# A recommendation tower on one core: the first slot reordered, loads released singly, a VectorE wait at each unit, and two second layers moved behind the last gram

## What was changed

In the first slot TensorE does its first share of picks ahead of the second group of transposes, and one group of tile 1 instead of two ahead of the pair transposes of tile 0; ScalarE's order follows. SyncE releases the weight loads one after another, each behind a sign of progress of TensorE. VectorE waits, before each onehot unit but the first, until the unit before it is complete. In the last slot, layer 2 of tile 13 moves behind the last gram, that of tile 14 is done in two halves around the first transpose of the packed pairs, in another bank, and the relus of tile 14 and the third layer of tile 13 move behind the gram too.

```diff
--- before.py
+++ after.py
@@ -250,6 +250,7 @@
         pre1 = pb("pre1", [P, M1, P])
         pairs_ps = small[0:CHUNK, 0:CHUNKS * P].rearrange("p (c s) -> p c s", c=CHUNKS)
         pre2 = small[:, 0:H2]
+        late_pre2 = pre1[:, 0:H2 // P, :].rearrange("p m s -> p (m s)")
         pre1_bank = pre1[:, :, :].rearrange("p m s -> p (m s)")
 
         halves = [[bank[0:ROWS_PER_PART, s * WIDE:(s + 1) * WIDE] for s in range(2)]
@@ -303,7 +304,12 @@
         WEIGHT_DMAS = 4
         LAST = TILES - 1
 
-        EARLY_GROUPS = 2
+        EARLY_GROUPS = 1
+
+        def pre2_of(t):
+
+
+            return late_pre2 if t == LAST - 1 else pre2
 
         def by_batch(v):
 
@@ -399,14 +405,18 @@
 
             sp.wait_ge(turned_full, 5)
             load_table(FIRST_TABLES)
+            load_ids(FIRST_COUPLES + 2)
+            sp.wait_ge(gram_full, 1)
             sp.dma_start(w1d2, w1_dense.rearrange("(a p) n -> p a n", a=2)).then_inc(w1d_landed, 16)
-            load_ids(FIRST_COUPLES + 2)
+            sp.wait_ge(turned_full, FIRST_GROUP[1] + 1)
             sp.dma_start(w1p[:, :, :], w1_pairs.rearrange("(c p) n -> p c n", c=CHUNKS)).then_inc(w1p_landed, 16)
-            sp.dma_start(w2s[:, :, :], w2.rearrange("(c p) n -> p c n", p=P)).then_inc(weights_landed, 16)
+            sp.wait_ge(turned_full, FIRST_GROUP[1] + 2)
             with nc.allow_non_contiguous_dma(reason="a few hundred words, once"):
                 sp.dma_start(b1s[:, :], b1.rearrange("(c p) -> p c", p=P)).then_inc(weights_landed, 16)
             sp.dma_start(b2s[:, :], on_all(b2)).then_inc(weights_landed, 16)
             sp.dma_start(w3s[:, :], on_all(w3.rearrange("n o -> (n o)"))).then_inc(weights_landed, 16)
+            sp.wait_ge(turned_full, FIRST_GROUP[1] + 3)
+            sp.dma_start(w2s[:, :, :], w2.rearrange("(c p) n -> p c n", p=P)).then_inc(weights_landed, 16)
             asked = FIRST_COUPLES + IDS_BUFFERS
             for t in range(TILES):
                 if 1 < t + 1 < TILES:
@@ -517,15 +527,15 @@
                 act.wait_ge(zeroed, 1)
                 keep_ended(0, GAP_Z)
                 keep_turned(0, 0)
-                keep_turned(0, 1)
                 split_first(3)
                 keep_ended(0, GAP_A)
+                keep_turned(0, 1)
                 split_first(4)
                 keep_turned(0, 2)
                 split_first(5)
+                keep_ended(0, GAP_B)
                 for i in range(SMALL_TABLES, FIRST_TABLES):
                     split_first(i)
-                keep_ended(0, GAP_B)
                 keep_turned(0, 3)
                 keep_ended(0, GAP_C)
                 for g in range(4, len(groups_of(0))):
@@ -565,11 +575,10 @@
                 keep_turned(t, 0)
                 keep_turned(t, 1)
                 keep_ended(t, GAP_A, GAP_B)
-                keep_turned(t, 2)
-                relu_h1(t - 1)
-                for g in range(3, len(groups_of(t))):
+                for g in range(2, len(groups_of(t))):
                     keep_turned(t, g)
                 keep_gram(act, nc.scalar.copy, t, ACT_QUADRANTS, gram_kept_act)
+                relu_h1(t - 1)
 
                 act.wait_ge(dots_ready, t + 1)
                 by_vec = packed[:, :].rearrange("p (v k) -> p v k", k=SHIFTS)
@@ -622,6 +631,9 @@
                     k = COUPLE_AT[r, i // 2] - FIRST_COUPLES
                     dve.wait_ge(ids_landed[k % IDS_BUFFERS], 16 * (k // IDS_BUFFERS + 1))
                     spread = idb[k % IDS_BUFFERS][0:ROWS_PER_PART, i % 2, :]
+
+                if u > 0:
+                    dve.wait_ge(onehot_ready, u)
                 if u >= UNIT_BUFFERS:
                     dve.wait_ge(onehot_used, u - UNIT_BUFFERS + 1)
                 half = PARTS_OF[i] // 2
@@ -650,7 +662,7 @@
                 dve.wait_ge(pre2_full, t + 1)
                 if t > 0:
                     dve.wait_ge(y_ready, t)
-                nc.vector.tensor_tensor(z2, pre2, b2s[:, :], ALU.add).then_inc(z2_ready, 1)
+                nc.vector.tensor_tensor(z2, pre2_of(t), b2s[:, :], ALU.add).then_inc(z2_ready, 1)
                 dve.wait_ge(z2_ready, t + 1)
                 nc.vector.scalar_tensor_tensor(weighted, z2, 0.0, w3s[:, :], ALU.max, ALU.mult,
                                                accum_out=y[:, t:t + 1]).then_inc(y_ready, 1)
@@ -688,8 +700,6 @@
                     split_last(FIRST_TABLES)
                 if t == 2:
                     dve.wait_ge(weights_landed, 16 * WEIGHT_DMAS)
-                if t == LAST:
-                    layer3(t - 2)
                 keep_blocks(t)
                 if t < LAST:
                     fold(t)
@@ -701,8 +711,8 @@
             nc.vector.transpose(dots[:, 0:first, :], by_vec[:, 0:first, :]).then_inc(dots_ready, 1)
             nc.vector.transpose(dots[:, first:VECS, :], by_vec[:, first:VECS, :])
             nc.vector.transpose(dots[:, VECS:VECS + SHIFTS, :], by_vec[:, 0:SHIFTS, :]).then_inc(dots_ready, 1)
-            layer3(LAST - 1)
-            layer3(LAST)
+            for t in range(LAST - 2, TILES):
+                layer3(t)
 
         @block.tensor
         def _(pe):
@@ -738,15 +748,16 @@
                                                 start=False, stop=(c == CHUNKS - 1))
                 last.then_inc(pre1_full, 1)
 
-            def layer2(t):
+            def layer2(t, first=0, end=M1):
 
                 if t + 1 < LAST:
 
                     pe.wait_ge(pairs_kept, t + 2)
-                for c in range(M1):
+                for c in range(first, end):
                     pe.wait_ge(h1_ready, t * M1 + (c + 1))
-                    last = nc.tensor.matmul(pre2, h1[:, c, :], w2s[:, c, :], start=(c == 0), stop=(c == M1 - 1))
-                last.then_inc(pre2_full, 1)
+                    last = nc.tensor.matmul(pre2_of(t), h1[:, c, :], w2s[:, c, :], start=(c == 0), stop=(c == M1 - 1))
+                if end == M1:
+                    last.then_inc(pre2_full, 1)
 
             def turn(t, g):
 
@@ -806,8 +817,8 @@
                 pe.wait_ge(eye_landed, 16)
 
                 turn(0, 0)
+                pick(0, GAP_A)
                 turn(0, 1)
-                pick(0, GAP_A)
                 turn(0, 2)
                 pick(0, GAP_B)
                 turn(0, 3)
@@ -852,23 +863,26 @@
                 turn(t, 1)
                 pick(t, GAP_A)
                 pick(t, GAP_B)
-                layer2(t - 2)
                 turn(t, 2)
                 layer1(t - 1)
                 for g in range(3, len(groups_of(t))):
                     turn(t, g)
                 grams(t)
-                pe.wait_ge(z2_ready, t - 1)
-                layer2(t - 1)
+                layer2(t - 2)
 
 
                 for m in range(M1):
                     nc.tensor.matmul(final_pre1[m], w1d[:, m * P:(m + 1) * P], dense_t[t % 2][:, :], start=True, stop=False)
+
+
+                pe.wait_ge(h1_ready, t * M1)
+                layer2(t - 1, 0, M1 // 2)
 
                 pe.wait_ge(gram_kept_act, (t + 1) * FILLS)
                 pe.wait_ge(gram_kept_dve, (t + 1) * FILLS)
                 pe.wait_ge(packed_ready, t + 1)
                 nc.tensor.transpose(final_pairs[0], packed[:, 0:CHUNK], ident[:, :]).then_inc(pairs_full, 1)
+                layer2(t - 1, M1 // 2, M1)
                 pe.wait_ge(packed_ready, t + 2)
                 for c in range(1, CHUNKS):
                     last = nc.tensor.transpose(final_pairs[1][:, (c - 1) * P:c * P],
```

## What the kernel has to compute

```python
e = jnp.stack([tbl_f[ids[:, f]] for f in range(26)], axis=1)       # 2048 x 26 x 128
sd = jnp.einsum('bfd,bd->bf', e, dense)                            # vector . dense
ss = jnp.einsum('bfd,bgd->bfg', e, e)[:, iu, ju]                   # pairs f < g
h = jnp.concatenate([dense, sd, ss, dense], axis=1)                # 2048 x 607
h = jnp.maximum(h @ W_top1 + b_top1, 0.0)                          # 607 x 512
h = jnp.maximum(h @ W_top2 + b_top2, 0.0)                          # 512 x 256
y = h @ W_top3                                                     # 256 x 1
```

## Baseline

| | before |
|---|---|
| median of 3 runs | 384.66 us |
| profiled execution | 385.48 us, span 383.6 us |
| TensorE matmul busy | 351.5 us (92%) |
| VectorE busy | 295.0 us (77%) |
| ScalarE busy | 177.4 us (46%) |
| GpSimd busy | 274.0 us (71%) |
| onehot comparisons on VectorE, small tables (L630) | x376, 387 ns mean |
| gathers on GpSimd (L434) | x276, 992 ns mean |
| relu of layer 1 on ScalarE (L492) | x60, 368 ns mean |

### Profiler output for the unedited kernel

One profiled execution on the slowest core, in us unless ns is written; L12 is line 12 of the kernel. 1 busy time (PEld: TensorE's weight loads), 2 busy tenths in 40 slices (PEclk: granted clock), 3 DMA queues, 4 the chain that ended last, 5 costly groups with the idle time before them and its releaser, 6 DMA issues.

```text
span 383.6 us, 10584 instructions
## 1 busy us (share of the span) xinstructions
PE 351.5 (92%) x4250; PEld 334.9 (87%) x4250; DVE 295.0 (77%) x795; ACT 177.4 (46%) x446; POOL 274.0 (71%) x280
## 2 busy tenths in 40 slices
PE   6498689898969999999999999999999999999885
PEld 4497579798959989999999999999999999998874
DVE  7979894987927949796897959796998869783342
ACT  3363535635415444544525445445536344455453
POOL 5778777577887777777777777777777777777700
PEclk9879969999989999999999999999999999999999
DMA  6986946372332642327233442335232732222200
GB/s 169 236 188 150 204 133 145 97 87 73 57 69 51 107 94 69 85 66 123 69 76 71 98 105 71 84 71 125 64 83 72 110 82 74 56 56 57 56 9 3
DMA packets 24040, 35.42 MB, mean 92 GB/s; under 512 B 6700, under 2 KB 17843, under 8 KB 23991
## 3 DMA queue, kind: packets, MB, share of 16 engines
q1 hardware_dynamic: 15158, 16.64, 22.5%
q0 software_dynamic: 8832, 18.11, 19.0%
HBM read 34.71 MB, written 0.01 MB: 91 GB/s over the span
## 4 chain that ended last, share of the span: by engine, by line
PE 66%; POOL 14%; issue 6%; DMA 6%; DVE 5%; ACT 1%; POOLq 0%; DVEq 0%
PE picked L725 26%; POOL rows L434 14%; PE gram L781 14%; PE pre L737 8%; PE turned L762 6%; DMA rows<-in_table,idx 6%; PE small L748 5%; PE pre L734 3%; DVE onehot L630 3%; PE small L794 2%; ACT blocks L336 1%; DMA idx<-in_ids 0%; DVE parts L606 0%; POOLq L197 0%; ACT vecs L453 0%
## 5 line engine op out<-in xcount | busy, mean ns | idle before, releaser
L434 POOL DMA_INDIRECT rows<-in_table,idx x276 | 273.8, 992 | 90.3 <-issue 76.2
L725 PE MATMUL picked<-onehot,parts 125*128 125x256 f32 x1208 | 164.7, 292 | 3.4 <-DVE onehot L630 3.1
L725 PEld LDWEIGHTS picked<-onehot,parts 125*128 125x128 f32 x1208 | 152.9, 196 | 4.9 <-issue 2.8
L630 DVE TENSOR_SCALAR onehot<-idb,rowid_small 125x256 fp32r<-125x256 int32 (+1 forms) x376 | 117.3, 387 | 0.4 <-PE picked L725 0.4
L336 DVE COPY blocks<-gram 27x216 f32<-27x216 f32 x96 | 36.9, 386 | 60.5 <-PE gram L781 55.8
L453 ACT COPY vecs<-turned 128x512 f32<-128x512 f32 (+1 forms) x80 | 42.4, 574 | 65.6 <-PE turned L762 65.5
L336 ACT COPY blocks<-gram 27x216 f32<-27x216 f32 x160 | 52.6, 329 | 38.4 <-PE gram L781 34.9
L781 PE MATMUL gram<-vecs 128*59 128x54 f32 x2048 | 65.4, 222 | 4.3 <-ACT vecs L469 0.8
L781 PEld LDWEIGHTS gram<-vecs 128*59 128x59 f32 x2048 | 61.0, 136 | 9.0 <-ACT blocks L336 3.9
L630 DVE TENSOR_SCALAR onehot<-idb,rowid_large 125x256 fp32r<-125x256 int32 (+1 forms) x220 | 67.8, 382 | 0.0
L762 PE MATMUL turned<-ident,rows 128*128 128x128 f32 x276 | 40.2, 278 | 14.3 <-DMA rows<-in_table,idx 14.3
(11 more groups left out here) (58 smaller groups left out, 123.8 us busy)
## 6 DMA issues: line engine op xcount, KB each, us to landing
idb<-in_picked_ids SPq DMA_DIRECT2D x28, 256.0 KB
rows<-in_table,idx POOLq DMA_INDIRECT x276, 2.6
vecs<-in_table SPq DMA_DIRECT2D x6, 448.0 KB
staged<-in_table SPq DMA_DIRECT2D x3, 560.0 KB
dense_rows<-in_dense SPq DMA_DIRECT2D x16, 64.0 KB
idb<-in_picked_ids SPq DMA_DIRECT2D x7, 128.0 KB
w1p<-in_w_pairs SPq DMA_DIRECT2D x1, 702.0 KB
late<-in_w_dense SPq DMA_DIRECT2D x1, 512.0 KB
```

Of the source, the lines that this page charges most:

```text
L434: pool.indirect_dma_start(rows[:, n % ROW_BUFFERS, :], None, tables[f], bass.IndirectOffsetOnAxis(ap=idx[:, t, f:f + 1], axis=0),).then_in ...
L630: last = nc.vector.tensor_scalar(onehot[u % UNIT_BUFFERS][:, c, :], spread, rowid[i][:, at:at + 1], None, ALU.is_equal)
L725: last = nc.tensor.matmul(dst, parts[i][:, c, a, :], onehot[u % UNIT_BUFFERS][:, c % half, :], start=(c == 0 and a == 0), stop=(c == PARTS ...
```

## On the chip

Change in run time: -2.6%.

The changed kernel takes 375.06 us (four runs, 374.73 to 375.25) against 384.94 us for the kernel before (four runs beside it). The ratio is 0.9738, with a 95% interval of 0.9709 to 0.9767: 9.9 us faster, where 4.4 us was forecast.

The account below looks back on a forecast made before the run. Three stretches were taken to set the time, with TensorE mostly setting the pace from the stall to the last tile: -1.5 - 3.4 + 0.5 = -4.4, so 384.66 becomes 380.2 us, range 376.5 to 383.2.

Parts of the forecast that it names:

- The stall: Gather of 10.26 us near 98 us: a wait at each unit breaks the VectorE run, saving TensorE's 3.42 us wait; -3.4 us.
- The price of the wait: VectorE's wait at each unit costs 0.1 to 0.15 us: about 2 us to the first gram, 1 more near 70 to 85.
- The head: Start of the kernel: TensorE's wait for tile 1 rows goes, less the cost of VectorE's waits; net about -1.5 us.
- a wait of -3.6: TensorE's 3.63 us wait before the second transposed group of tile 1 goes, with one early group and loads released singly.
- -0.5 for the order: Reordering the first slot may return half a microsecond.
- The tail: Last slot: TensorE time freed ahead of the last gram is awaited by nobody, work behind it grows; about +0.5 us.
- The piece forecast as a cost behind the gram: Behind the last gram, added second layer (about 0.9 us ahead of each transpose step) and tile 14 relus; about +0.5 us.

Follow-up runs that it names:

- the run meant to tell: The kernel before with 24 small GpSimd memsets ahead of the gather that took 10.26 us; ten executions, median 385.06 us.

## Looking back

### Why the prediction had the direction and half of the size

The forecast was a gain of 4.4 us; it was 9.9. The main cause is one gather of GpSimd. In the profiled execution before, it took 10.26 us instead of 0.94 and ended 0.8 us after VectorE had finished a run of 46 onehot comparisons without a break. With a wait of VectorE on its own last unit, and nothing else changed, the gather took 0.95 us and the kernel 378.44 us instead of 384.56: 6.1 of the 9.9 us. With a single such wait, placed 24 comparisons into the run, the gather took 4.47 us and ended about 0.9 us after it.

**The stall: mechanism right, mis-sized (-3.4 forecast, -6.1 measured).** This is the step that failed most. The forecast held that from the stall on TensorE mostly sets the pace, so that only its own first wait for the late rows counts, 3.42 us. With the wait of VectorE alone, gram 4 came 44.10 us after gram 2 instead of 50.60, 6.5 us sooner. The missing 3.1 us have two parts. The next tile's rows were late again:

```profile
134.92 0.44 PE L762 MATMUL turned<-ident,rows 128*128 128x128 f32 x2 [1.12 <-DMA rows<-in_table,idx]
```

And after TensorE's first pause its granted clock fell, by the windows of the trace before:

```profile
100.00:110.00 10.00, 7.30 (x57) 6.86 (x55) 7.04 (x27) 2.25 (x4) 9.39 (x3) 1.00 0.44 70
110.00:120.00 10.00, 9.03 (x159) 8.62 (x160) 3.24 (x7) 3.67 (x11) 7.56 (x9) 0.83 0.22 55
```

The same stretch after the whole change, and in the changed kernel without the wait at each unit, in an execution that had the long gather:

```profile
110.00:120.00 10.00, 10.00 (x83) 9.64 (x80) 8.83 (x22) 5.06 (x14) 7.58 (x8) 1.00 0.27 65
```

```profile
110.00:120.00 10.00, 9.89 (x180) 9.44 (x179) 6.21 (x13) 4.51 (x14) 7.56 (x9) 1.00 0.20 54
```

The columns are the stretch, its length, the busy time of TensorE, its weight loads, VectorE, ScalarE and GpSimd, then the granted clock, the DMA share and GB/s. In the kernel before TensorE was busy for 7.30 of 10 us, then worked at a mean of 0.83 (a mix of its levels of 1.2 and 2.4 GHz). The last of these executions had almost the same waits for rows, 3.37 and 1.32 us, but kept 1.00, and its gram 4 came 49.22 us after gram 2, 1.4 us less than in the kernel before. Taking its waits for rows off the 6.5 us leaves 2.0 in the kernel before, and off the 5.1 us there it leaves 0.4, so the clock's share is about 1.5 us, an estimate from one execution each.

The Trainium skill, "SBUF — State Buffer", section "Who interferes with whom", has VectorE and GpSimd share one pair of ports: a VectorE instruction in a mode that uses two ports takes the pair for its whole length, and whichever starts second blocks fully; `tensor_scalar`, which the comparisons are, can enter such a mode where its operands allow it. Its section "SBUF: two separate sides" adds that GpSimd, locked out, can't write the descriptors of a DMA that it issues. By that rule a gather can be stopped behind a comparison, and the trace agrees for the gather of 10.26 us. But that one was held through a whole run of comparisons, not through one, and the other 124 gathers that began inside unbroken runs of 16 or more comparisons in the same trace took at most 1.05 us. In which mode the comparisons ran no row shows, and that the port is what they contend for was not tested apart from this.

**The price of the wait: wrong (3 us forecast, about 0.3 measured).** It was put at 0.1 to 0.15 us a unit, some 3 us in all. With the wait alone, gram 0 started 0.08 us later than in the kernel before (36.82 and 36.74 us), gram 2 came 23.68 us after gram 1 instead of 23.46, and from gram 4 to gram 14 both took 212.02 us. Most pairs of units in the head, like this one of after and of before, take the same time; the first pair takes 0.2 us and the pair of large tables 0.5 us more than before:

```profile
12.96 2.64 DVE L642 TENSOR_SCALAR onehot<-idb,rowid_small 125x256 fp32r<-125x256 f32 x8
```

```profile
12.88 2.63 DVE L630 TENSOR_SCALAR onehot<-idb,rowid_small 125x256 fp32r<-125x256 f32 x8
```

The 0.27 us per comparison that the estimate came from was itself a sign of the stall: it was the rate of VectorE while GpSimd was shut out. A later run of the kernel before, beside which gathers went on at 0.94 us each, takes 0.31 us per comparison without any wait in it:

```profile
187.97 10.02 DVE L630 TENSOR_SCALAR onehot<-idb,rowid_small 125x256 fp32r<-125x256 int32 x32
```

With the wait taken out of the changed kernel, the four executions that by their times had no long gather took 374.04 to 376.04 us, against 375.06 with it.

**The head: about -2.4 us against -1.5, in part for a wrong reason.** The forecast's own terms for it, a wait of -3.6, a price of +2 and +1 and -0.5 for the order, add up to -1.1, not -1.5. With the last slot put back, the changed kernel took 376.07 us, and with the wait at each unit alone 378.44: the difference is the head. TensorE's wait of 3.63 us for the second group of tile 1 did go, as forecast; its size varies, as with the wait at each unit alone it was 1.87 us. The forecast gave part of the credit to the loads released one by one. They were not needed: with all loads issued as before, the changed kernel took 374.46 us and TensorE waited for no rows there. The new order, with that group behind the pair transposes, was enough. The clock was also lower behind the pause: between 50 and 60 us it was 0.80 before and 1.00 after. A part is given back by gram 2 (lead 3.81, then 2.73 us), where TensorE waits for onehots, 2.23 us instead of 1.51:

```profile
68.97 1.19 PE L735 MATMUL picked<-onehot,parts 125*128 125x256 f32 x8 [2.23 <-DVE onehot L642]
```

It waits 2.16 us there without the wait at each unit too, so this comes with the earlier head and is hardly the price of that wait.

**The tail: wrong sign (+0.5 forecast, -1.0 measured).** The forecast read the trace before, in which the rows of the last gather came last, and held that time freed on TensorE ahead of the last gram was time nobody waits for. There GpSimd was late from the stall: it gathers for 17 x 1.25 = 21.2 us a tile and TensorE needs 21.3, so a lateness is hardly made up in eleven tiles. From tile 5 to 13 the last gather of a tile began 7.1 to 7.2 us ahead of its gram, and 9.1 to 9.4 us with the wait at each unit alone. The margin was small, though: TensorE waited only 0.81 us for the last rows, and a forecast of the whole sum had to redo this step with the stall gone. Then the last gather begins at 352.80 us instead of 363.60, and with the old last slot the second layer and the relus are in the chain ahead of the last gram. With the old last slot in the changed kernel, the last gram came 18.43 us after the one before it instead of 16.81, and the time was 376.07 instead of 375.06. (An execution of the changed kernel without the wait, with the long gather in it, also had 16.77 us between these grams, since TensorE had lost more time on the way; so the stall doesn't always hide the gain. The new last slot alone, on the kernel before, was not run.) The piece forecast as a cost behind the gram was right: 0.3 us, where 0.5 was said.

By the medians of single runs: the wait -6.1, the head -2.4, the last slot -1.0, together -9.5 of the 9.9 measured. The executions of each of these kernels with the wait lie up to 2.3 us apart, so the two smaller terms are rough; by the grams of single traces the last slot is 1.6 us ahead of the last gram less 0.3 behind it.

### What to carry to other kernels

Look at the longest single instruction of a group, not only at its mean: one gather of 10.26 us among 276, most of them 0.94, hid behind a mean of 992 ns and was worth 6 us. If its end coincides with the end of a long unbroken run on VectorE, a wait of VectorE on its own last result is a cheap way to let GpSimd in, even where nothing depends on it. And when a change removes a delay, work out the rest of the sum on the trace as it will be: what was off the path because another engine was late may be on it afterwards.

### What the runs showed that was not expected

- The long gather is a matter of chance, judged by the times. The kernel before had one execution in seven at 377.05 us in one job, and in another, of thirteen, ten at 383.14 to 386.94 and three at 377.37, 379.92 and 382.10. The changed kernel without the wait had two in six above 383 us. All sixteen executions of the four kernels with the wait at each unit lie between 373.58 and 378.87 us.
- Few gathers are caught, and a pause of GpSimd seems to have a part in it. In the four traces without the wait at each unit, 506 gathers began inside unbroken runs of 16 or more comparisons. Of these, 501 began after GpSimd had stood idle for at most 0.51 us, and none took over 1.06 us. Five began after more than 1 us: four, after 1.57 to 1.97 us, were held for 4.47 to 10.26 us, and one, after 1.17 us, took 1.02. The four stand at the same place of the schedule, so this shows no cause; the run meant to tell left GpSimd standing still for 1.57 us. With the wait at each unit in place, the gather behind the same 1.97 us took 0.95.
- A pause of TensorE can cost more than its length, where the granted clock falls behind it: 0.83 and 0.80 in the ten microseconds from 110 and from 50 us in the trace before, 1.00 in the same stretches once the pauses were gone. It doesn't follow each time: behind a pause of 3.37 us, in the changed kernel without the wait, it stayed at 1.00.
